# Block-diagonal cross-attention keys through DRAM instead of a GpSimd product, one unit further ahead

### What is the reference?

```python
x = x + _L0_attn_ref(_layernorm(x), W_attn, b_attn, W_proj, b_proj)
x = x + _L0_xattn_ref(_layernorm(x), ctx_1024, ctx_1024, q_w, q_b, k_w, k_b, v_w, v_b, o_w, o_b)
x = x + _L0_ffn_ref(_layernorm(x), gate_w, gate_b, w1, b1, w2, b2)

# in _L0_xattn_ref, with H = 16 heads of d = 8 and a window W = 64
q = apply_rope(heads(query @ q_w.T + q_b)) * d ** (-0.5)
k = apply_rope(heads(key @ k_w.T + k_b))
scores = where(mask, -inf, einsum('bhqd,bhqwd->bhqw', q, k[:, :, window, :]))
probs = softmax(scores)
```

### What was edited?

The block-diagonal keys of cross units are no longer a product on POOL. A scratch tensor in DRAM, with two rings of 128 x 896 floats, is filled with zeros once. For each cross unit SP then issues two stores that write the keys' runs of 56 floats to their diagonal places, waits for them, and issues one load of the whole 448 KB into `kbd`. For this the keys are computed one unit earlier: in step r PE projects the queries of unit r + 2 and the keys of unit r + 3, so the context is transposed one unit earlier too, and DVE and POOL handle the queries of unit r + 1 together with the keys of unit r + 2. PE waits for the load and for the queries at the head of a step instead of `s_kbd`. The loads of the context stand in the same SP program behind the load of the keys. Self-attention units keep the product.

```diff
+        key_blocks = nc.dram_tensor("key_blocks", [2, P, 2 * HH * SEQ], FP32, kind="Internal").ap()
...
-        xt = sb("xt", [P, 2, 2 * P])
-        qkt = sb("qkt", [P, 2, 2, P])
+        xt = sb("xt", [P, 5, P])
+        qkt = sb("qkt", [P, 4, P])
...
+        def in_ctx(w):
+            return 2 + w % 3
+        def keys_loaded(w):
+            return 16 * ((w - PAIRS) // 2 + 1)
+        BLOCKS = 2 * HH * SEQ
+        def key_diagonal(w, h):
+            return bass.AP(tensor=key_blocks.tensor, offset=(w % 2 * P + HH * HD * h) * BLOCKS,
+                           ap=[[HD * BLOCKS + SEQ, HH], [BLOCKS, HD], [HH * SEQ, 2], [1, SEQ]])
...
-            with sp.Fori(1, PAIRS // 2) as i:
-                for ring in range(2):
-                    sp.wait_ge(s_xt, i * 2 + (ring + PAIRS - 1))
+            sp.wait_ge(f_set, 2)
+            for ring in range(2):
+                sp.dma_start(key_blocks[ring], y[:, 0, 0:7, :].rearrange("p n d -> p (n d)")).then_inc(s_blank, 16)
+            sp.wait_ge(s_blank, 32)
+            for u in range(PAIRS - 3, UNITS - 2):
+                w = u + 2
+                if w >= PAIRS:
+                    ring = w % 2
+                    sp.wait_ge(s_ropeq, w + (1 - PAIRS))
+                    if w >= PAIRS + 2:
+                        sp.wait_ge(s_keys[ring], keys_loaded(w - 2))
+                    for h in range(2):
+                        lanes = slice(HH * HD * h, HH * HD * (h + 1))
+                        sp.dma_start(key_diagonal(w, h), qkt[lanes, 2 + ring, :].rearrange("p (b k) -> p b k", b=2)[:, :, 0:SEQ]).then_inc(s_spread[ring], 16)
+                    sp.wait_ge(s_spread[ring], 2 * keys_loaded(w))
+                    sp.wait_ge(s_sc, w - 1)
+                    sp.dma_start(kbd[:, ring, :, :, :].rearrange("p b h k -> p (b h k)"), key_blocks[ring]).then_inc(s_keys[ring], 16)
+                n = u + 5 - PAIRS
+                if 2 <= n < PAIRS:
+                    sp.wait_ge(s_xt, u + 3)
                     for b in range(2):
-                        sp.dma_start(context[SPAD * b:SPAD * b + SEQ, ring, :],
...
+                        sp.dma_start(context[SPAD * b:SPAD * b + SEQ, n % 2, :], io["ctx"][2 * n + b, 0:SEQ, :]).then_inc(s_ctx[n % 2], 16)
...
                 if 0 <= r < UNITS:
-                    pe.wait_ge(s_kbd, u + 1)
+                    if in_a(r):
+                        pe.wait_ge(s_kbd, u + 1)
+                    else:
+                        pe.wait_ge(s_keys[u % 2], keys_loaded(u))
+                        pe.wait_ge(s_ropeq, u + (2 - PAIRS))
...
-                    if in_b(r + 2):
-                        pe.wait_ge(s_ctx[par], (u - (PAIRS - 2 + par)) * 16 + 32)
-                        last = nc.tensor.transpose(bank(FRONT, P, 2 * P), context[:, par, :], ident)
+                    if in_b(r + 3):
+                        n = u + 3 - PAIRS
+                        pe.wait_ge(s_ctx[n % 2], n // 2 * 32 + 32)
+                        last = nc.tensor.transpose(bank(FRONT, P, 2 * P), context[:, n % 2, :], ident)
...
+                    blocks = range(0 if in_b(r + 2) else 2, 4 if in_b(r + 3) else 2)
+                    if len(blocks):
...
+                        for n in blocks:
+                            last = nc.tensor.matmul(real(bank(QKV, n * P, (n + 1) * P)), wx[:, n, :], real(xt[:, par if n < 2 else in_ctx(u + 3), :]),
                                                     start=False, stop=True, skip_group_check=True)
...
-                if in_b(r + 1):
+                if in_b(r + 1) or in_b(r + 2):
...
+                    m = slice(0 if in_b(r + 1) else 2, 4 if in_b(r + 2) else 2)
                     nc.vector.tensor_tensor(
...
-                if in_b(r + 1):
-                    pool.wait_ge(s_rope, u + (2 - PAIRS))
-                    pool.wait_ge(s_kbd, u)
-                    both = ropes[:].rearrange("p (n m) t -> p n m t", m=2)
-                    nc.gpsimd.tensor_tensor(qkt[:, 1 - par, :, :], both[:, :, 0, :], both[:, :, 1, :], ALU.add).then_inc(s_ropeq, 1)
...
+            def turn(u, r):
+                par = r % 2
+                pool.wait_ge(s_rope, u + (3 - PAIRS))
+                pool.wait_ge(s_sc, u)
+                if in_b(r + 2):
+                    pool.wait_ge(s_kbd, PAIRS) if r + 2 < PAIRS + 2 else pool.wait_ge(s_spread[par], 2 * keys_loaded(u))
...
+                nc.gpsimd.tensor_tensor(to, both[:, n, 0, :], both[:, n, 1, :], ALU.add).then_inc(s_ropeq, 1)
...
-                if 0 <= r + 1 < UNITS and r >= 0:
+                if in_a(r + 1) and r >= 0:
                     next_keys(u, r)
+                if in_b(r + 1) or in_b(r + 2):
+                    turn(u, r)
```

More of the change, by code:

```diff
@@ L246, in build @@
         s_pick = sem("s_pick")
+        s_keys, s_spread, s_blank = [sem(f"s_keys{n}") for n in range(2)], [sem(f"s_spread{n}") for n in range(2)], sem("s_blank")
         s_stats, s_aggr, s_var, s_rstd, s_xn = (sem(f"s_{n}") for n in ("stats", "aggr", "var", "rstd", "xn"))
@@ L623, in step @@
                         wait(pe, s_qk, u * 2 + 4)
-                    else:
-                        pe.wait_ge(s_rope, u + (2 - PAIRS))
+                    if r + 3 > PAIRS:
+                        pe.wait_ge(s_rope, u + (3 - PAIRS))
                     if in_a(r + 2):
                         for n in range(2):
-                            last = nc.tensor.matmul(real(bank(QKV, n * P, (n + 1) * P)), wqkv[:, n * DIM:(n + 1) * DIM], real(xt[:, par, 0:P]),
+                            last = nc.tensor.matmul(real(bank(QKV, n * P, (n + 1) * P)), wqkv[:, n * DIM:(n + 1) * DIM], real(xt[:, par, :]),
                                                     start=True, stop=True)
-                    else:
-                        if r + 2 == PAIRS:
+                    blocks = range(0 if in_b(r + 2) else 2, 4 if in_b(r + 3) else 2)
+                    if len(blocks):
+                        if r + 3 == PAIRS:
                             pe.wait_ge(s_pick, 1)
-                        nc.tensor.matmul(bank(QKV), bias_rows[:, 0:DIM], bias_pick[:], start=True, stop=False, skip_group_check=True)
-                        for n in range(4):
-                            last = nc.tensor.matmul(real(bank(QKV, n * P, (n + 1) * P)), wx[:, n, :], real(xt[:, par, 0:P] if n < 2 else xt[:, par, P:2 * P]),
+                        lanes = slice(blocks[0] * P, (blocks[-1] + 1) * P)
+                        nc.tensor.matmul(bank(QKV, lanes.start, lanes.stop), bias_rows[:, 0:DIM], bias_pick[:, lanes], start=True, stop=False, skip_group_check=True)
+                        for n in blocks:
+                            last = nc.tensor.matmul(real(bank(QKV, n * P, (n + 1) * P)), wx[:, n, :], real(xt[:, par if n < 2 else in_ctx(u + 3), :]),
                                                     start=False, stop=True, skip_group_check=True)
@@ L638, in step @@
                 if 0 <= r + 1 < UNITS:
[L639 removed]
+                    src, wv = (xt[:, 1 - par, :], wqkv[:, 2 * DIM:3 * DIM]) if in_a(r + 1) else (xt[:, in_ctx(u + 1), :], wx[:, 4, :])
                     half_d = DIM // 2
@@ L743, in step @@
                     wait(act, s_v, u + 1)
-                    n = P if in_a(r + 2) else 2 * P
-                    nc.scalar.copy(xt[:, par, 0:n], bank(FRONT, 0, n)).then_inc(s_xtc, 1)
+                    if in_b(r + 3):
+                        to = xt[:, par:in_ctx(u + 3) + 1:in_ctx(u + 3) - par, :]
+                        nc.scalar.copy(to, bank(FRONT, 0, 2 * P).rearrange("p (n t) -> p n t", n=2)).then_inc(s_xtc, 1)
+                    else:
+                        nc.scalar.copy(xt[:, par, :], bank(FRONT, 0, P)).then_inc(s_xtc, 1)
                 if 0 <= r < UNITS:
```

28 lines of the change are left out of this document (15 added, 13 removed).

### What does the profiler show before the change?

The page is one execution under the profiler, slowest core; times in us unless marked ns, Lnnn a source line. Parts: engine busy times, 40 slices in busy tenths (PEclk is TensorE's granted clock), DMA queues, the critical chain, the costliest instruction groups (busy, mean ns, idle before and its releaser), DMA issues. The chain is left out here.

```text
span 303.7 us, 10305 instructions
## 1 busy us (share of the span) xinstructions
PE 256.6 (84%) x3198; PEld 201.7 (66%) x3199; DVE 212.2 (70%) x774; ACT 182.5 (60%) x532; POOL 183.5 (60%) x208
## 2 busy tenths in 40 slices
PE   5979999999999998978798886776999999999200
PEld 5746666757676775756475564565998999999100
DVE  5467876776777878989798976747597566665151
ACT  1387878888766766674567485552466666667000
POOL 7679553443554645679787877553577765555351
PEclk9999999999999999999799999887899999999955
DMA  6995000000000000001010000103223222221182
GB/s 157 282 335 150 2 1 0 0 0 2 2 24 12 16 11 10 12 23 31 19 33 23 20 18 16 33 18 78 58 86 98 81 70 75 57 62 41 24 281 66
DMA packets 19196, 17.66 MB, mean 58 GB/s; under 512 B 2945, under 2 KB 14901, under 8 KB 19156
## 3 DMA queue, kind: packets, MB, share of 16 engines
q1 hardware_dynamic: 15222, 11.54, 14.2%
q0 software_dynamic: 2304, 3.98, 3.8%
q10 hardware_dynamic: 1630, 1.65, 1.8%
HBM read 11.93 MB, written 5.94 MB: 59 GB/s over the span
## 5 line engine op out<-in xcount | busy, mean ns | idle before, releaser
L1193 POOL TENSOR_TENSOR kbd<-qkt,early 128x896 f32<-128x896 f32 x32 | 54.0, 1688 | 3.7 <-ACT qkt L769 2.4
L1247 POOL DMA_INDIRECT expert_out<-outrow,dest x35 | 34.9, 997 | 22.7 <-DVE weight L1090 15.0
L1203 POOL TENSOR_TENSOR rstd<-vareps,neghalf 128x1 f32<-128x1 f32 x32 | 17.8, 557 | 49.6 <-DVE vareps L891 48.3
L724 ACT ACTIVATE probs<-shifted 128x448 f32<-128x448 f32 x64 | 36.9, 577 | 15.4 <-DVE shifted L836 14.8
L1134 POOL DMA_INDIRECT expert_slots<-rows,slot x32 | 32.3, 1009 | 21.3 <-DVE slot L979 14.6
L529 PE MATMUL ps<-early,probs 128*128 128x128 f32 x256 | 40.7, 282 | 2.5 <-ACT probs L724 2.1
L831 DVE TENSOR_REDUCE top<-ps 128x16 f32<-128x896 f32 x32 | 34.9, 1090 | 9.9 <-PE ps L521 9.7
L836 DVE TENSOR_TENSOR shifted<-ps,top 128x448 f32<-128x448 f32 x64 | 39.5, 619 | 2.0 <-DVE top L831 0.2
L805 ACT ACTIVATE hidt<-ps,w_now 128x128 f32<-128x128 f32 x140 | 40.1, 375 | 0.1
L686 PE MATMUL ps<-xgt,w_now 128*128 128x128 f32 x280 | 39.6, 286 | 0.6 <-ACT xgt L799 0.4
L729 ACT COPY pt<-ps 128x512 f32<-128x512 f32 x64 | 37.5, 585 | 4.1 <-PE ps L529 1.1
(11 more groups left out here) (180 smaller groups left out, 548.0 us busy)
## 6 DMA issues: line engine op xcount, KB each, us to landing
w<-in_w SPq DMA_DIRECT2D x1, 2048.0 KB, 9.0
later_rows<-expert_slots SPq DMA_DIRECT2D x25, 65.0 KB
context<-in_ctx SPq DMA_DIRECT2D x32, 28.0 KB
y<-expert_out SPq DMA_DIRECT2D x4, 224.0 KB
y<-expert_out ACTq DMA_DIRECT2D x4, 224.0 KB
x<-in_x SPq DMA_DIRECT2D x2, 336.0 KB
early_rows<-expert_slots SPq DMA_DIRECT2D x10, 65.0 KB, 1.9
expert_out<-outrow,dest POOLq DMA_INDIRECT x35, 2.2
```

The source lines that it names most:

```text
L724: nc.scalar.activation(probs[:, h, :, 0:SEQ], shifted[:, h, :, :], ACT.Exp).then_inc(s_exp, 1)
L1193: nc.gpsimd.tensor_tensor(kbd[:, 1 - par, :, :, :], keys.unsqueeze(2).broadcast_to([P, 2, HH, SEQ]), headsel.unsqueeze(1).unsqueeze(3).bro ...
L1247: nc.gpsimd.indirect_dma_start(ybuf, bass.IndirectOffsetOnAxis(ap=dest[:, n:n + 1], axis=0), outrow[:, n, :], None, bounds_check=2 * YROWS ...
```

### How long did it take before?

| what | value |
|---|---|
| median of three runs | 304.58 us |
| profiled execution, its own time | 305.38 us |
| its span, from the first to the last instruction | 303.7 us |
| granted TensorE clock, mean | 0.945 |
| PE busy | 256.6 us (84%) |
| DVE busy | 212.2 us (70%) |
| POOL busy | 183.5 us (60%) |
| ACT busy | 182.5 us (60%) |
| key products on POOL (L1193), 32 of 1.688 us | 54.0 us |

### Faster or slower?

The edit saved 2.8% of the run time.

Median after: 295.89 us (295.06 to 297.37, 4 runs), beside 304.66 us before; ratio 0.9715, 95% interval 0.967 to 0.976, so 8.8 us faster. The forecast was 295.5. The profiled execution took 295.06 us (span 293.3), where the sum had given 296.3.

What follows compares the result with a forecast made beforehand. PE bounds early cross steps, DVE held under POOL's product the router steps. -7.0 - 2.65 + 0.6 = -9.05 us took the profiled 305.38 to 296.3, and 0.8 lower for the median: 295.5 us, range 293.5 to 302.0.

Steps and rivals of the forecast that it cites:

- The bound: Cross-attention loop: PE bounds steps before the router has work; beside the router DVE is late, steps becoming 6.0 to 6.3 us.
- PE's floor: Router-stage cross steps: PE's work alone was put at 5.83 us a step, a floor not reached.
- The 7.0 us under the product: DVE time stretched under POOL's key product: 6.28 us from xn in steps 20 to 28, 0.72 from gapsum in step 30.
- Scatters do not hold xn: Odd router steps: POOL's row scatters, moved to the product's place, were taken to cost xn 0; up to 3 us by rule.
- The clock, 2.65 us: Low-clock stretches in steps 24 and 30, losing 1.25 and 1.41 us, were both taken as gone; chance of low clock or xn partly held 0.20.
- step 29 by DVE, so the saving there is lost: Step 29 loses the last unit's key work on PE, but being bound by DVE was to gain nothing.
- step 13 (foreseen 0.6): PE-bound step 13 gains the keys of unit 16, with a context transpose and bias product: 0.6 us added.
- D = 6.5 us: Chain from POOL's sum through two stores and the load; bounds 6.1 to 9.7 us, taken as hidden at cost 0.
- Rival 2's price: Late keys cost (D-7.1) once, five steps of (D-8.2)/2, eleven of (D-8.5)/2; chance 0.18 a little late, 0.12 a loss.

Runs made afterwards that it cites:

- the two slowed kernels: Kernel after with each unit's pair of stores issued and awaited twice, 320.22 us; the same with all context loads issued ahead of the units, 316.06 us.

### Why the prediction held, and where it did not

- *The bound.* Held: PE-bound steps are 5.42 us before and after (93.40, 98.82, 104.24 us), router steps 5.6 to 6.5, and 7.2 in step 30, instead of the 6.0 to 6.3 foreseen. Steps 20 and 29 (5.64 and 5.69) lie below the 5.83 that was taken for PE's floor: it is the mean of two steps, not a floor of each.
- *The 7.0 us under the product.* Held: steps 20 to 28 give 0.68 + 0.23 + 0.69 + 1.34 + 0.69 + 0.01 + 0.70 + 1.22 + 0.70 = 6.26 (without step 24's 1.25 of clock), foreseen 6.28; step 30 gives 0.65, foreseen 0.72. The product put back shows that it is the product; that it acts through the DVE instruction that it holds is read from the ends that agree and from the steps, which shrink by what xn loses.
- *Scatters do not hold xn.* Held: in steps 25 and 27 xn (148.24, 160.78) begins 0.15 us into a scatter of 1.03 us (148.10, 160.63) and takes 0.34 and 0.33. The rule of the Trainium skill ("SBUF — State Buffer", "Who interferes with whom"), that whichever began first keeps the port pair to its end, agrees with the product (gapsum at 1.54 us in the kernel before with xn moved) and does not carry over to these indirect DMAs.
- *The clock, 2.65 us.* Here a step failed: "I take both stretches as gone". The first went (step 24 at 1.00, 1.25 us): its scores take 0.92 us in all seven profiles without the product and with keys in time, where PE waits for rows 0.6 to 0.9 us, and 1.6 to 1.7 in the three with the product, where it waits 1.6 to 2.0. The second stayed, 4.32 us from shift to maximum instead of 4.31. I had argued that the wait for rows shrinks, and it did, from 1.54 to 0.88 us; but this wait does not settle the clock of step 30, which was high behind 1.54 us in one profile and low behind 0.88 in another. The term's size was right (2.91 us where the clock stayed), and what makes the clock fall there stays open.
- *"step 29 by DVE, so the saving there is lost".* Also wrong, by 0.63 us in our favour: the step fell from 6.32 to 5.69 us. That and the 0.57 us of step 13 (foreseen 0.6) nearly cancel. The sum at the last maximum is -6.91 - 1.25 - 0.63 + 0.57 = -8.22, foreseen -9.05.
- *The hand-over.* Not in the sum at all: 2.2 us more in the profiled execution, which the ledger puts behind the loop. Other executions of the kernel after took 295.8 to 297.4, and in a later comparison its median was 297.24, 7.2 us below the kernel before beside it. So part of the closeness of 295.5 to 295.89 is luck.
- *D = 6.5 us.* Held as a sum, not in its parts: a store's issue takes 0.62 us, not 0.32; the pair has landed about 1.5 us after the end of its issue (23.5/16), below the lower bound of 2.2; the load takes 3.6, not 3.3. By the Trainium skill's "DMA: Bandwidth & Descriptors" (sections "Why a DMA increments its semaphore by 16 and not by 1" and "Specifications") the prediction had put D near 8.9; the 1.5 us of these pairs do not bear that out.
- *Rival 2's price.* It took D as a sum of lengths and let only PE wait for it. In the two slowed kernels D came out at 11.3 and 10.45, over the 9.0 and 9.2 reckoned, as SP, busy with the unit before, set the pace with a round of 7.0 to 7.3 us; the prediction has no term for that. Up to a D of 8.0 nothing was lost; what 8.9 would have cost was not measured.

That the lead alone, without the route through DRAM, brings nothing was not tried; nor whether another queue for the load would keep it out of the stores' way.

### What carries over to other kernels?

An instruction on a slow engine is worth what stands still under it: measure that by the spread of one repeated instruction. Moving the victim alone gained little here, as the hold passed to a later one. A chain of store, wait and load through one DMA queue was free here while its whole length fitted into its lead. Beside the chain, reckon the round of the engine that issues it: when its issues and waits for one unit take longer than a step, they set the pace. A low-clock stretch can come and go between executions behind the same waits, so one profile does not show its cause; fill the waits, and compare medians and clocks of many runs.

### What I had not expected

- Stores of 128 runs of 56 elements take 0.62 us each to issue on SP, twice the 0.32 of a context load, and then land in 1.5 us as a pair.
- A small store behind a load of 448 KB on the same queue landed with it (95.50 and 95.53 us), 2.4 us after its issue instead of 1.4.
- SP, which only issues DMAs and waits for them, bounded two of these kernels with a round of 7.0 and 7.3 us.
- In the kernel before with xn moved, POOL's product held also a shift of two SBUF operands and two elements for 0.97 us, against 0.14 where nothing holds it.
- A gain of 0.87 us at the start of the tiles was gone 23 us later (PE free of the load of later rows at 220.99 us in both profiles, though SP issued it at 219.03 in one and 218.71 in the other). What holds that load was not tried.
